# A Mamba block on eight cores: its last units by direction, its LayerNorm on positions, and column sums issued one pair of units later

## The chip, the cores and the metric

The kernel runs on the 8 cores of one Trainium2 chip. Every core runs the same program on two of the 16 images; nothing is exchanged between cores. The metric is the device time in microseconds of the slowest core. Each core has TensorE (PE in the profile), VectorE (DVE), ScalarE (ACT), GpSimd (POOL) and SyncE (SP), which issues most of the DMAs. Each engine works through its own queue in order and waits on semaphores for the others. Matrix results land in PSUM, all else lies in SBUF.

## The reference

A small attention layer is followed by a Mamba layer that runs over each image in four scan directions (as it is, columns turned, rows turned, both turned). What the change touches is the end of this:

```python
def step(state, inp):
    dt_t, B_t, C_t, u_t = inp
    dA = jnp.exp(dt_t[:, :, None] * A)
    state = dA * state + dt_t[:, :, None] * B_t[:, None, :] * u_t[:, :, None]
    y = jnp.einsum('bin,bn->bi', state, C_t)
    return (state, y)
...
y = ys.transpose(1, 0, 2) + hs * Dp
y = y * jax.nn.silu(gate)
return y @ W_out.T
...
h = x + mamba_mixer(rmsnorm(x, rms_w1), ...)
return rmsnorm(h, rms_wf)
...
o = (out[0] + out[1][:, :, ::-1] + out[2][:, ::-1] + out[3][:, ::-1, ::-1]) / 4.0
return layernorm(o, ln_w, ln_b)
```

An image has 16 x 16 = 256 positions and 64 channels, the inner width is 128, and each inner channel has 16 states.

## The kernel before

The recurrence is cut into 32 units (`UNITS`). A unit belongs to one image `b`, one half `h` (two of the four directions, 512 columns), one half of the inner channels `q`, and four of the 16 states; two states stand on the partitions beside 64 channels, and two (`PER`) lie behind each other, so that a unit is a tile of 128 x 1024. Units 0 to 7 are image 0, half 0; 8 to 15 its half 1; 16 to 31 the same of image 1. For unit `n`:

- `spread_du` (PE) puts the 64 channels' step times input on the 128 partitions of `ps_u`. It runs only where `loads()` says so, for the first unit of eight and for the odd ones, and it waits until all earlier DVE inputs have been computed from `ps_u`.
- `scan_input` multiplies it by B into the ring `x_in` of 4 buffers; on DVE, but for every fourth unit (`POOL_INPUTS`) on POOL, from a copy `du2` that ACT makes (`du_copy`).
- `decay` (ACT) writes exp(step times A) into the PSUM ring `ps_dec` of 2 buffers.
- `scan` (DVE) runs the recurrence over 1024 columns into the ring `state` of `H_RING` buffers.
- `product` (POOL) multiplies the states by C in place; for the last unit DVE does.
- `sum_states` (PE) adds the states of a pair of units into `ps_y` by matrix products with an identity matrix. It waits for both products.

After the eight units of a half, `gated` (DVE) multiplies `ps_y` by the gate, `skip` (PE) may start the next half's `ps_y`, and `hid_start` and `hid` (PE) form the residual stream of the half; `hid_squares`, `hid_mean`, `hid_log`, `hid_inverse` and `hid_norm` are its RMS norm. When both halves of an image are there, the LayerNorm follows with the channels on partitions: `out_means` (PE) centres, `out_squares` (ACT) squares and copies, `out_square` (PE) averages, `out_log` and `out_inverse` (ACT) give the inverse root, `out_norm` (DVE) multiplies, `out_final` (PE) turns to positions on partitions and applies weight and bias, and `out_copy` (ACT) copies out for the store on SP.

The order of the work is written by hand: each engine has a loop over `n` with lines such as `if n == 10: gated(0, 0)`. PE at step `n` issues `spread_du(n + 2)`, then what the step's `if`s name, then at odd `n` from 3 on `sum_states(n - 3)`. DVE at step `n` runs `scan(n)`, then `scan_input(n + 2)`, then the rest. `warm` issues products of a zero matrix, which nobody reads.

## Time and profile before

| what | value |
|---|---|
| time, median of 3 runs | 154.66 us (154.6 to 155.35) |
| time of the profiled execution | 155.74 us |
| its slowest core, first to last instruction | 153.9 us (core 3) |
| its fastest core | 149.1 us (core 5) |
| DVE busy on core 3 | 124.7 us, 81% |
| PE busy | 122.1 us, 79% |
| POOL busy | 94.8 us, 62% |
| ACT busy | 84.8 us, 55% |
| DVE `scan` | 32 of 2275 ns |
| POOL `product` | 31 of 2363 ns |
| PE `sum_states`, `spread_du` | 128 of 652 ns, 40 of 646 ns |

A matrix product of the kernel appears as two instructions, so the four products of a `sum_states` are eight. The page and the rows are of core 3 unless another core is named. Core spans differ by up to 4.8 us although all run the same instructions; what the time measures is the longest.

### The profile page before, as it was taken

What the parts mean: (1) busy time and instruction counts of PE and PEld (TensorE: products, weight loads), DVE (VectorE), ACT (ScalarE), POOL (GpSimd) and SP (SyncE); (2) the same over time, 40 slices, a digit from 0 to 9 for tenths busy, and PEclk for the clock granted to TensorE, in tenths of its full rate; (3) what the DMA queues carried; (4) which work ended last, traced back from release to release, by engine and by line L of the source; (5) the groups of instructions that cost most, each with busy time, mean ns of one, the idle gap of its engine ahead of it and who ended that gap; (6) DMA issues with size and microseconds to landing.
All of it is one profiled execution on the core that took longest, in us unless ns stands there. A gap on an engine that the chain in (4) does not pass through costs nothing.

```text
span 153.9 us, 1509 instructions; the slowest of 8 cores (149.1 to 153.9 us)
## 1 busy us (share of the span) xinstructions
PE 122.1 (79%) x410; PEld 52.4 (34%) x410; DVE 124.7 (81%) x133; ACT 84.8 (55%) x164; POOL 94.8 (62%) x55
## 2 busy tenths in 40 slices
PE   7987989939994999659986577876884889659971
PEld 7874634304331233122331112312221332216751
DVE  2170787999999999999977999999599999995111
ACT  3178797892789166954272964365445633810241
POOL 7000000004979996999996099999938999991000
PEclk9999999995999999996999999998799599999999
DMA  2910003689992999988999499993000000000000
GB/s 57 182 80 0 0 0 137 85 134 250 236 257 39 197 282 291 364 189 216 235 260 307 99 191 249 280 262 88 2 0 0 2 0 21 0 0 0 0 0 17
DMA packets 6616, 19.27 MB, mean 125 GB/s; under 512 B 1232, under 2 KB 1616, under 8 KB 6608
## 3 DMA queue, kind: packets, MB, share of 16 engines
q1 hardware_dynamic: 5456, 17.09, 45.3%
q10 hardware_dynamic: 1152, 2.10, 3.8%
q14 instruction: 5, 0.04, 0.2%
q8 instruction: 3, 0.05, 0.1%
HBM read 16.95 MB, written 2.23 MB: 125 GB/s over the span
## 4 chain that ended last, share of the span: by engine, by line
POOL 27%; PE 27%; issue 20%; ACT 12%; DMA 7%; DVE 4%; ACTq 1%; POOLq 0%; DVEq 0%
POOL state L1030 24%; PE ps_y L538 6%; PE ps_dec L395 6%; DMA c_rep<-c_stage 6%; POOL x_in L1038 3%; ACT ps_dec L858 2%; PE ps_w L502 2%; PE ps_w L481 2%; DVE state L1228 1%; PE ps_u L517 1%; DMA c_stage<-c_rows 1%; PE ps_y L528 1%; DVE x_in L1217 1%; ACT L921 1%; ACT c_rows L818 1%
## 5 line engine op out<-in xcount | busy, mean ns | idle before, releaser
L1030 POOL TENSOR_TENSOR state<-state,c_rep 128x1024 f32<-128x1024 f32 x31 | 72.2, 2363 | 33.6 <-DMA c_rep<-c_stage 33.3
L1228 DVE TENSOR_TENSOR_SCAN state<-ps_dec,x_in 128x1024 f32<-128x1024 f32 x32 | 72.4, 2275 | 0.9 <-ACT ps_dec L858 0.8
L858 ACT ACTIVATE ps_dec<-step,a_neg 128x510 f32<-128x510 f32 x60 | 38.7, 678 | 21.9 <-DVE state L1228 20.5
L538 PE MATMUL ps_y<-state,packed 128*64 128x512 f32 x128 | 33.8, 652 | 7.9 <-POOL state L1030 7.9
L1217 DVE TENSOR_TENSOR x_in<-ps_u,b_rep 128x1024 f32<-128x1024 f32 x25 | 30.0, 1203 | 3.6 <-PE ps_u L517 3.6
L517 PE MATMUL ps_u<-whole,packed 128*128 128x512 f32 x40 | 22.5, 646 | 8.8 <-DVE x_in L1217 8.8
L1038 POOL TENSOR_TENSOR x_in<-du,b_rep 128x1024 f32<-128x1024 f32 x7 | 16.5, 2356 | 10.2 <-ACT du L843 10.2
L538 PEld LDWEIGHTS ps_y<-state,packed 128*64 128x64 f32 x128 | 8.2, 144 | 29.9 <-POOL state L1030 15.4
L395 PE MATMUL ps_dec<-warm_zero 128*128 128x128 f32 x84 | 14.0, 316 | 1.1 <-DVE warm_zero L1076 1.1
L517 PEld LDWEIGHTS ps_u<-whole,packed 128*128 128x128 f32 x40 | 6.8, 196 | 21.9 <-issue 19.4
L395 PEld LDWEIGHTS ps_dec<-warm_zero 128*128 128x128 f32 x84 | 13.1, 227 | 3.1 <-DVE warm_zero L1076 1.1
L502 PE MATMUL ps_w<-whole,packed 128*128 128x512 f32 x16 | 9.6, 685 | 2.3 <-DVE whole L1188 2.2
L835 ACT ACTIVATE step<-ps_w 128x512 f32<-128x512 f32 x8 | 4.8, 594 | 10.7 <-PE ps_w L502 10.7
L866 ACT ACTIVATE hsq<-ps_w 128x256 f32<-128x256 f32 x4 | 1.5, 366 | 9.1 <-PE ps_w L555 9.1
L502 PEld LDWEIGHTS ps_w<-whole,packed 128*128 128x128 f32 x16 | 2.8, 204 | 7.7 <-DVE whole L1188 5.5
L528 PE MATMUL ps_y<-u_act,diag_d 128*128 128x512 f32 x8 | 4.9, 700 | 0.0
L481 PE MATMUL ps_w<-u_act,packed 128*128 128x512 f32 x8 | 4.9, 700 | 0.0
L790 ACT ACTIVATE soft<-soft 128x512 f32<-128x512 f32 x4 | 2.5, 630 | 3.8 <-DVE soft L1182 3.4
L809 ACT ACTIVATE b_rows<-ps_w 128x512 f32<-128x512 f32 x4 | 2.4, 596 | 4.0 <-PE ps_w L481 4.0
L1248 DVE TENSOR_TENSOR yg<-ps_y,gate 128x512 f32<-128x512 f32 x4 | 2.7, 681 | 2.1 <-PE ps_y L538 2.1
L1257 DVE TENSOR_TENSOR hnorm<-ps_w,hln 128x256 f32<-128x256 f32 x4 | 1.6, 410 | 3.2 <-ACT hln L877 3.2
L580 PE MATMUL ps_w<-osq,mean_w 128*128 128x256 f32 x4 | 1.8, 540 | 3.0 <-ACT ocen L885 3.0
(161 smaller groups left out, 134.1 us busy)
## 6 DMA issues: line engine op xcount, KB each, us to landing
c_rep<-c_stage SPq DMA_DIRECT2D x16, 512.0 KB, 11.7
b_rep<-b_stage SPq DMA_DIRECT2D x14, 512.0 KB, 10.1
b_stage<-b_rows ACTq DMA_DIRECT2D x4, 256.0 KB, 7.6
c_stage<-c_rows ACTq DMA_DIRECT2D x4, 256.0 KB, 5.9
packed<-in_packed SPq DMA_DIRECT2D x1, 875.0 KB, 6.9
packed<-in_packed SPq DMA_DIRECT2D x1, 129.0 KB, 3.0
xa<-in_x_t SPq DMA_DIRECT2D x2, 64.0 KB, 2.5
out<-ofin SPq DMA_DIRECT2D x2, 64.0 KB, 1.7
```

The lines of the kernel that those rows point to most:

```text
L395: mm(bank[:, 0:128], warm_zero[:, :], warm_zero[:, :], start=True, stop=True)
L481: mm(b_bank(b, h)[:, :], w("w_b"), u_act[b][:, half(h)], start=True, stop=True).then_inc(b_mm, 1)
L502: mm((w0 if k == q == 0 else w1)[:, :], select(q), whole[b][:, STEP, half(h)], start=True, stop=True).then_inc(step_spread, 1)
L517: mm(ps_u[:, :], select(u.q), whole[u.b][:, DU, u.cols], start=True, stop=True).then_inc(du_spread, 1)
L528: mm(ps_y[:, :], diag_d[:, :], u_act[b][:, half(h)], start=True, stop=False)
L538: last = mm(ps_y[ROWS * u.q:ROWS * (u.q + 1), :], w("ident2"), state[(n + i) % H_RING][:, m, :], start=False, stop=(u.j == STEPS - 1 and m ...
L835: f(step2[k % 2][:, q, :], (w0 if k == q == 0 else w1)[:, :], ACT.Copy).then_inc(step2_done, 1)
L858: last = f(later(ps_dec[n % 2][:, HALF * m:HALF * (m + 1)]), later(taken), ACT.Exp, scale=a_neg[:, at:at + 1])
L1030: tt(held, held, c_rep[u.k % 2][:, PER * u.j:PER * (u.j + 1), :], ALU.mult).then_inc(products, 1)
L1038: tt(x_in[n % X_RING][:, :, :], du2[u.k % 2][:, :].unsqueeze(1).broadcast_to((128, PER, HALF)), b_rep[u.k % 2][:, PER * u.j:PER * (u.j + 1 ...
L1217: v.tensor_tensor(x_in[n % X_RING][:, :, :], ps_u[:, :].unsqueeze(1).broadcast_to((128, PER, HALF)), b_rep[u.k % 2][:, PER * u.j:PER * (u. ...
L1228: v.tensor_tensor_scan(state[n % H_RING][:, :, :].rearrange("p m t -> p (m t)"), ps_dec[n % 2][:, :], x_in[n % X_RING][:, :, :].rearrange( ...
```

## The change

It has three parts. In the text, the names of the program are kept; in the changed file all line numbers are larger by some tens.

1. **The loop.** The state ring has 8 buffers instead of 6, and PE issues `sum_states(n - 5)` where it issued `sum_states(n - 3)`. `skip` moves from steps 11, 19, 27 of PE to 12, 20, 28, and `gated` from steps 10, 18, 26 of DVE to 11, 19, 27. Unit 29 has its input on POOL instead of unit 30. To make room, `sig` and `soft` are one buffer each instead of two, and `theta`, `attn` and `x2sq` share memory with `hnorm`, `soft` and `sig`.
2. **The last two units by direction.** Decays, inputs and states of units 30 and 31 are laid out direction by direction. DVE scans them in four pieces of 512 columns (30 and 31 of the first direction, then of the second). POOL takes three of the four products, DVE the last. `sum_last(0)` adds the first direction to `ps_y`, `sum_last(1)` puts the second by itself into `ps_u`. `gated(1, 1)` no longer waits for the latter; `gated_last` and `hid_last` add it.
3. **The LayerNorm on positions.** `out_centred` and `out_scaled` (PE) multiply the normed stream, as the stationary operand, by centring matrices of 64 columns, so that positions come to stand on partitions; ACT squares, DVE adds along a row (`out_variance`), ACT takes logarithm and exponential of 128 x 2 numbers, and DVE's `out_final` multiplies, adds the bias and writes the output tile.

The core of the diff:

```diff
-X_RING, H_RING = 4, 6
-POOL_INPUTS = (6, 10, 14, 18, 22, 26, 30)
+X_RING, H_RING = 4, 8
+POOL_INPUTS = (6, 10, 14, 18, 22, 26, 29)
...
         xa = each("xa", [POOLED + C, L])
-        theta = each("theta", [128, L])
+        hnorm = sb("hnorm", [128, 2, L])
+        sig, soft = sb("sig", [I, HALF]), sb("soft", [I, HALF])
+        theta = [hnorm[:, b, :] for b in range(IMAGES)]
...
-                pe.wait_ge(products, min(n + SPLIT, UNITS - 1))
-                if n + SPLIT == UNITS:
-                    pe.wait_ge(last_product, 1)
+                pe.wait_ge(products, n + SPLIT)
...
+            def sum_last(d):
+
+                if d == 0:
+                    pe.wait_ge(first_parts, 2)
+                else:
+                    pe.wait_ge(first_parts, 3)
+                    pe.wait_ge(last_part, 1)
+                for m in range(PER):
+                    for n in (UNITS - 2, UNITS - 1):
+                        u = Unit(n)
+                        last = mm((ps_y, ps_u)[d][ROWS * u.q:ROWS * (u.q + 1), L * d:L * (d + 1)], w("ident2"),
+                                  by_direction(flat(state[n % H_RING][:, :, :]))[:, m, d, :], start=(d == 1 and m == 0), stop=(m == PER - 1),
+                                  tile_position=(0, ROWS * u.q))
+                last.then_inc(sums, 1)
...
-                last.then_inc(hid_mm, 1)
+                              start=False, stop=(rows == 0 or b == 0 or h == 0))
+                if b == 0 or h == 0:
+                    last.then_inc(hid_mm, 1)
+
+            def hid_last():
+
+                pe.wait_ge(yg_last_done, 1)
+                mm(w1[C:, L:2 * L], w("w_out"), ordered(yg_last[:, :], DIRS - 1), start=False, stop=True
+                   ).then_inc(hid_mm, 1)
...
+                pe.wait_ge(hnorm_done, 2 * b + 2)
                 for k in range(CHUNKS):
-                    last = mm(w0[:, L + C * k:L + C * (k + 1)], onorm[:, 128 * k:128 * (k + 1)], w_fin[:, :],
-                              start=True, stop=True)
-                last.then_inc(ofin_mm, 1)
+                    for h in range(2):
+                        last = mm(bank[:, C * k:C * (k + 1)], hnorm[:, h, 128 * k:128 * (k + 1)], weights[:, :],
+                                  start=(h == 0), stop=(h == 1))
+                last.then_inc(counted, 1)
+
+            def out_centred(b):
+                out_means(b, w_mean, centred(b), ocen_mm)
+
+            def out_scaled(b):
+
+                if b == 1:
+                    pe.wait_ge(yg_done, 2 * IMAGES)
+                out_means(b, w_mean_ln, scaled(b), oscaled_mm)
...
                 if n == 24:
-                    out_means(0)
-                if n == 25:
-                    out_square(0)
-                if n == 27:
-                    out_final(0)
+                    out_scaled(0)
+                    out_centred(0)
                 if n == 29:
                     hid_mean(1, 0)
-                if n in (11, 19, 27):
+                if n in (12, 20, 28):
                     k = n // RUN
                     skip(k // 2, k % 2)
-                if n % SPLIT == 1 and n >= 3:
-                    sum_states(n - 3)
+                if n % SPLIT == 1 and n >= 5:
+                    sum_states(n - 5)
...
-            pe.wait_ge(scans, UNITS - 1)
-            warm(8)
-            sum_states(UNITS - 2)
+            sum_states(UNITS - 4)
+            pe.wait_ge(part_scans, 1)
+            pe.wait_ge(inputs, UNITS - on_pool(UNITS))
+            warm(6, ps_u)
+            sum_last(0)
+            sum_last(1)
             hid_start(1, 1)
-            warm(1)
             hid(1, 1)
+            hid_last()
             warm(4)
             hid_mean(1, 1)
             warm(3)
-            out_means(1)
-            warm(2)
-            out_square(1)
-            warm(2)
-            out_final(1)
+            out_centred(1)
+            out_scaled(1)
...
-                    last = f(later(ps_dec[n % 2][:, HALF * m:HALF * (m + 1)]), later(taken), ACT.Exp,
+                    into = later(ps_dec[n % 2][:, HALF * m:HALF * (m + 1)])
+                    if n >= UNITS - 2:
+                        into = by_direction(ps_dec[n % 2][:, :])[:, m, :, 1:]
+                    last = f(into, later(taken), ACT.Exp,
...
+                at_least(act, ovar_done, b)
+                f(osq[:, :, :], centred(b).rearrange("p (k c) -> p k c", k=CHUNKS), ACT.Square).then_inc(osq_done, 1)
...
+                f(oln[:, :], ovar[:, :], ACT.Ln, bias=eps[:, :], scale=1.0 / C).then_inc(oln_done, 1)
...
+                at_least(act, ofin_done, CHUNKS * b)
+                f(oinv[:, :], oln[:, :], ACT.Exp, scale=-0.5).then_inc(oinv_done, 1)
...
+            def product_part(n, d, i):
+
+                u = Unit(n)
+                pool.wait_ge(part_scans, i + 1)
+                pool.wait_ge(c_loaded[u.k % 2][u.j], 16 * (u.k // 2 + 1))
+                held = state[n % H_RING][:, d, :].rearrange("p (m t) -> p m t", m=PER)
+                tt(held, held, part(c_rep[u.k % 2][:, PER * u.j:PER * (u.j + 1), :], d), ALU.mult).then_inc(first_parts, 1)
...
+            product_part(UNITS - 2, 0, 0)
+            product_part(UNITS - 1, 0, 1)
+            product_part(UNITS - 2, 1, 2)
...
+                if n >= UNITS - 2:
+                    v.tensor_tensor(by_direction(flat(x_in[n % X_RING][:, :, :])),
+                                    ps_u[:, :].rearrange("p (d t) -> p d t", d=2).unsqueeze(1).broadcast_to((128, PER, 2, L)),
+                                    b_rep[u.k % 2][:, PER * u.j:PER * (u.j + 1), :].rearrange("p m (d t) -> p m d t", d=2),
+                                    ALU.mult).then_inc(inputs, 1)
+                    return
...
+            def scan_part(n, d):
+
+                dve.wait_ge(inputs, n + 1 - on_pool(n))
+                dve.wait_ge(decays, n + 1)
+                at_least(dve, sums, (n - H_RING) // SPLIT + 1)
+                v.tensor_tensor_scan(state[n % H_RING][:, d, :], ps_dec[n % 2][:, HALF * d:HALF * (d + 1)],
+                                     x_in[n % X_RING][:, d, :], 0.0,
+                                     ALU.mult, ALU.add).then_inc(part_scans, 1)
...
+            def gated_last():
+
+                dve.wait_ge(sums, 2 * IMAGES * STEPS + 1)
+                v.tensor_tensor(grid(yg_last[:, :]), grid(ps_u[:, L:2 * L]), grid(gate[1][:, 1, :])[:, ::-1, :], ALU.mult
+                                ).then_inc(yg_last_done, 1)
...
+                dve.wait_ge(osq_done, b + 1)
+                at_least(dve, oln_done, b)
+                v.tensor_reduce(ovar[:, :], osq[:, :, :], AX.X, ALU.add).then_inc(ovar_done, 1)
...
+                dve.wait_ge(oscaled_mm, b + 1)
+                at_least(dve, stored, 16 * b)
+                for k in range(CHUNKS):
+                    v.scalar_tensor_tensor(ofin[:, k, :], scaled(b)[:, C * k:C * (k + 1)], oinv[:, k:k + 1], w("ln_b"),
+                                           ALU.mult, ALU.add).then_inc(ofin_done, 1)
...
                 if n == 10:
+                    softplus_max(1, 0)
+                if n == 11:
                     gated(0, 0)
-                    softplus_max(1, 0)
                 if n == 11:
                     conv_times_sigmoid(1, 1)
                 if n == 14:
                     softplus_cap(1, 1)
                 if n == 15:
                     softplus_max(1, 1)
-                if n == 18:
+                if n == 19:
                     gated(0, 1)
                 if n == 20:
                     hid_norm(0, 0)
                 if n == 23:
                     hid_norm(0, 1)
                 if n == 26:
-                    out_norm(0)
+                    out_variance(0)
+                if n == 27:
                     gated(1, 0)
-            product(UNITS - 1)
+                if n == 28:
+                    out_final(0)
+            for d in range(2):
+                for n in (UNITS - 2, UNITS - 1):
+                    scan_part(n, d)
+            product_part(UNITS - 1, 1)
             hid_norm(1, 0)
             gated(1, 1)
+            gated_last()
             hid_norm(1, 1)
-            out_norm(1)
+            out_variance(1)
+            out_final(1)
```

Queue of PE around the end of the first half of image 0, from `spread_du(13)` on, before:

```order
L517 MATMUL ps_u<-whole,packed 128x512
L502 MATMUL ps_w<-whole,packed 128x512
L528 MATMUL ps_y<-u_act,diag_d 128x512
L538 MATMUL ps_y<-state,packed 64x512 x4
L481 MATMUL ps_w<-u_act,packed 128x512
L502 MATMUL ps_w<-whole,packed 128x512
L517 MATMUL ps_u<-whole,packed 128x512
```

and in the changed kernel:

```order
L536 MATMUL ps_u<-whole,packed 128x512
L521 MATMUL ps_w<-whole,packed 128x512
L555 MATMUL ps_y<-state,packed 64x512 x4
L500 MATMUL ps_w<-u_act,packed 128x512
L521 MATMUL ps_w<-whole,packed 128x512
L547 MATMUL ps_y<-u_act,diag_d 128x512
L536 MATMUL ps_u<-whole,packed 128x512
```

L517/L536 is `spread_du`, L502/L521 `spread_step`, L528/L547 `skip`, L538/L555 `sum_states`, L481/L500 `b_proj`. The sum there is of units 8 and 9 before and of units 6 and 7 now, and `skip` has gone behind the next two products.

Queue of DVE at the same place, from `scan_input(12)` on, before:

```order
L1217 TENSOR_TENSOR x_in<-ps_u,b_rep 128x1024
L1248 TENSOR_TENSOR yg<-ps_y,gate 128x512
L1188 SCALAR_TENSOR_TENSOR whole<-ps_w,packed,soft 128x512
L1228 SCALAR_TENSOR_TENSOR state<-ps_dec,x_in 128x1024
L1217 TENSOR_TENSOR x_in<-ps_u,b_rep 128x1024
L1203 SCALAR_TENSOR_TENSOR u_act<-ps_w,packed,sig 128x512
L1228 SCALAR_TENSOR_TENSOR state<-ps_dec,x_in 128x1024 x2
```

and now:

```order
L1256 TENSOR_TENSOR x_in<-ps_u,b_rep 128x1024
L1221 SCALAR_TENSOR_TENSOR whole<-ps_w,packed,soft 128x512
L1267 SCALAR_TENSOR_TENSOR state<-ps_dec,x_in 128x1024
L1256 TENSOR_TENSOR x_in<-ps_u,b_rep 128x1024
L1296 TENSOR_TENSOR yg<-ps_y,gate 128x512
L1236 SCALAR_TENSOR_TENSOR u_act<-ps_w,packed,sig 128x512
L1267 SCALAR_TENSOR_TENSOR state<-ps_dec,x_in 128x1024 x2
```

L1248/L1296 is `gated(0, 0)`, L1188/L1221 `softplus_max(1, 0)`, L1203/L1236 `conv_times_sigmoid(1, 1)`. `gated` has moved behind one scan and one input.

Queue of PE at the end, from `hid_mean(1, 0)` to `hid(1, 1)`, before:

```order
L566 MATMUL ps_w<-hsq,mean_w 128x256
L538 MATMUL ps_y<-state,packed 64x512 x8
L395 MATMUL ps_dec<-warm_zero 128x128 x8
L538 MATMUL ps_y<-state,packed 64x512 x4
L548 MATMUL ps_w<-x_1,packed 128x256
L395 MATMUL ps_dec<-warm_zero 128x128
L555 MATMUL ps_w<-yg,packed 64x256 x2
```

and now from the warm products behind `sum_states(28)` to `hid_last`, with buffer numbers:

```order
L414 MATMUL ps_u<-warm_zero 128x128 x6
L569 MATMUL ps_y<-state_6,packed 64x256
L569 MATMUL ps_y<-state_7,packed 64x256
L569 MATMUL ps_y<-state_6,packed 64x256
L569 MATMUL ps_y<-state_7,packed 64x256
L569 MATMUL ps_u<-state_6,packed 64x256
L569 MATMUL ps_u<-state_7,packed 64x256
L569 MATMUL ps_u<-state_6,packed 64x256
L569 MATMUL ps_u<-state_7,packed 64x256
L580 MATMUL ps_w1<-x2_1,packed 128x256
L587 MATMUL ps_w1<-yg_1,packed 64x256 x2
L595 MATMUL ps_w1<-yg_last,packed 64x256
```

The last sum has become two sums of 256 columns into two banks, and one product follows `hid(1, 1)`. Ahead of the warm products three sums (of units 24 to 29) now stand behind `hid_mean(1, 0)`; two stood there before.

## Rows read from the trace of the kernel before

**Rows 1.** The span and mean clock of single cores (core, span, mean granted TensorE clock).
```profile
core 3: 153.9 us, clock 0.956
...
core 5: 149.1 us, clock 0.985
```

**Rows 2.** DVE waits, core 3 timeline: start us, us, engine, line, operation, idle before and releaser.
```profile
52.75 1.23 DVE L1217 TENSOR_TENSOR x_in<-ps_u,b_rep 128x1024 f32<-128x1024 f32 x1 [0.29 <-PE ps_u L517]
...
82.34 1.22 DVE L1217 TENSOR_TENSOR x_in<-ps_u,b_rep 128x1024 f32<-128x1024 f32 x1 [0.93 <-PE ps_u L517]
...
110.72 1.23 DVE L1217 TENSOR_TENSOR x_in<-ps_u,b_rep 128x1024 f32<-128x1024 f32 x1 [1.79 <-PE ps_u L517]
```

**Rows 3.** The same view of DVE, core 5.
```profile
64.39 1.20 DVE L1217 TENSOR_TENSOR x_in<-ps_u,b_rep 128x1024 f32<-128x1024 f32 x1
...
79.10 1.22 DVE L1217 TENSOR_TENSOR x_in<-ps_u,b_rep 128x1024 f32<-128x1024 f32 x1 [0.59 <-PE ps_u L517]
```

**Rows 4.** A sum on TensorE behind a wait, timeline of core 3.
```profile
106.04 3.52 PE L538 MATMUL ps_y<-state,packed 128*64 128x512 f32 x8 [1.28 <-POOL state L1030]
```

**Rows 5.** Ten us of core 3: busy us of PE, PEld, DVE, ACT, POOL; PEclk; DMA share; GB/s.
```profile
100.00:110.00 10.00, 7.70 (x25) 2.07 (x22) 8.93 (x6) 5.87 (x11) 10.00 (x5) 0.83 0.50 137
```

**Rows 6.** TensorE around unit 11, timeline of core 5.
```profile
65.73 1.10 PE L517 MATMUL ps_u<-whole,packed 128*128 128x512 f32 x2 [1.84 <-DVE x_in L1217]
...
67.86 1.02 PE L528 MATMUL ps_y<-u_act,diag_d 128*128 128x512 f32 x2
68.81 1.94 PE L538 MATMUL ps_y<-state,packed 128*64 128x512 f32 x8
```

**Rows 7.** The last units, timeline of core 3, all engines.
```profile
123.19 1.20 DVE L1217 TENSOR_TENSOR x_in<-ps_u,b_rep 128x1024 f32<-128x1024 f32 x1
...
129.92 9.32 POOL L1030 TENSOR_TENSOR state<-state,c_rep 128x1024 f32<-128x1024 f32 x4
...
134.05 4.45 DVE L1228 TENSOR_TENSOR_SCAN state<-ps_dec,x_in 128x1024 f32<-128x1024 f32 x2
...
136.97 1.94 PE L538 MATMUL ps_y<-state,packed 128*64 128x512 f32 x8 [1.89 <-POOL state L1030]
...
138.53 1.79 DVE L1238 TENSOR_TENSOR state<-state,c_rep 128x1024 f32<-128x1024 f32 x1
...
138.84 2.05 PE L395 MATMUL ps_dec<-warm_zero 128*128 128x128 f32 x16
...
140.82 1.94 PE L538 MATMUL ps_y<-state,packed 128*64 128x512 f32 x8
...
142.80 0.69 DVE L1248 TENSOR_TENSOR yg<-ps_y,gate 128x512 f32<-128x512 f32 x1 [2.15 <-PE ps_y L538]
...
143.55 0.65 PE L555 MATMUL ps_w<-yg,packed 128*64 128x256 f32 x4
...
144.25 0.38 ACT L866 ACTIVATE hsq<-ps_w 128x256 f32<-128x256 f32 x1 [9.07 <-PE ps_w L555]
```

**Rows 8.** The output norm of the last image, timeline of core 3.
```profile
147.20 0.70 PE L573 MATMUL ps_w<-hnorm,w_mean 128*128 128x256 f32 x2 [0.21 <-DVE hnorm L1257]
...
148.72 0.67 PE L580 MATMUL ps_w<-osq,mean_w 128*128 128x256 f32 x2 [0.38 <-ACT ocen L885]
...
150.90 0.63 PE L587 MATMUL ps_w<-w_fin,onorm 65*128 65x64 f32 x4 [1.06 <-DVE onorm L1264]
151.57 0.28 ACT L901 ACTIVATE ofin<-ps_w 128x128 f32<-128x128 f32 x1 [1.25 <-PE ps_w L587]
```

**Rows 9.** Groups by line and shape, core 3: xcount, busy us, mean ns, idle before.
```profile
L1099 DVE SCALAR_TENSOR_TENSOR w_conv<-packed 128x128 f32<-128x128 f32 x4 | 1.1, 346 | 0.0
...
L1160 DVE TENSOR_REDUCE nmax<-ps_w 128x2 f32<-128x128 f32 x1 | 0.3, 292 | 0.6 <-PE ps_w L415 0.6
...
L735 ACT ACTIVATE erec<-eln 128x2 f32<-128x2 f32 x2 | 0.4, 204 | 0.1
...
L413 PE MATMUL ps_w<-pooled,theta 128*128 128x64 f32 x4 | 0.6, 262 | 0.0
```

137 lines of the change are left out of this document (59 added, 78 removed).

## The prediction

> **What bounds the kernel now.** I read the spans of the cores first. Core 3 takes 153.9 us, core 5 149.1 us, with the same instructions, and the longer one has the lower mean clock [rows 1]. So the time is that of a core that was held up in places, and a change can win by removing hold-ups as well as by removing work. Next the waits of DVE, the busiest engine: between unit 6 and the last scan it runs nearly without a gap, and where it stands still on core 3 it mostly waits for `spread_du` at the first unit of eight, 0.29 us before unit 8, 0.93 before unit 16 and 1.79 before unit 24 [rows 2]. Core 5 has 0.59 us before unit 16 [rows 3]. What PE did before shows in its own timeline: `sum_states` stood at the head of its queue waiting 1.28 us for POOL's product, then ran 3.52 us [rows 4], and `spread_du(24)` is behind it in the queue. The same sum takes 1.94 us elsewhere [rows 7]. In that stretch of 10 us the mean granted clock was 0.83 [rows 5], so part of it was granted the lower of the two levels, 1.2 GHz, and PE had stood idle right before. DVE's loop is thus at its limit except where PE's queue hands it a late input.
>
> From the last scan on there is one chain. Three POOL products after 129.92 release a sum at 136.97, 16 warm instructions follow, the last sum starts at 140.82, `gated` at 142.80, `hid` at 143.55, the squares at 144.25 [rows 7]. DVE's own last product was over at 138.53 + 1.79 = 140.32, half a microsecond before PE took it up: PE's queue is the bound there too. Then the LayerNorm goes back and forth between PE, ACT and DVE from 147.20 to 151.85 [rows 8], and the store takes the remaining 2.05 us.
>
> **Part 3, the LayerNorm.** Before: 151.57 + 0.28 - 147.20 = 4.65 us [rows 8]. Now: four products of 64 columns for `out_centred`. Two such products, of 65 rows, took 0.63 us with their end [rows 8] and four instructions of this shape have a mean of 262 ns, overlapping [rows 9]; four products should take 1.05 (bounds 0.8 and 1.3). The square over 128 x 128 is priced like the old output copy of that shape, 0.28. The row sum is like the reduction over 128 x 128, 0.29. The logarithm and exponential over 128 x 2 are 0.20 each. Two multiply-adds over 64 columns each are under the 0.35 of 128 columns [rows 9], together 0.4 (bounds 0.3 and 0.7). Five hand-overs at 0.04, as from 150.90 + 0.63 to 151.57 [rows 8], are 0.2. Sum 2.62, so 2.0 us are saved (1.5 to 2.4). `out_scaled` runs on PE meanwhile, about 1.05 us beside 1.0 us of square, row sum and logarithm, and costs nothing. The store is the same transfer.
>
> **Part 2, the last two units.** The scans keep their 2048 columns; cutting them in four adds starts, 0.1 us (0 to 0.4; no scan of 512 columns is in the trace, the two of 1024 take 4.45 [rows 7]). The time at which PE is released stays where it was, because POOL's chain is not shortened: product 29 at about 136.9, and the sum of units 28 and 29 until 138.84. Then six warm products instead of eight: 1.98 x 12/16 = 1.5, to 140.3. Each `sum_last` has half the columns of a sum, whose start to the next start is 1.87 us; with its overhead I take 1.0 (0.9 to 1.2), so both are over at 142.3. Then `hid_start` 0.6 (from 142.69 to 143.55 less a warm product), `hid` 0.6, `hid_last` 0.55: squares at 144.1, against 144.25. Finishing a direction early gains hardly anything, since `hid_last` and the second sum stand in the same PE queue: 0.1 us (-0.4 to +0.8).
>
> POOL's three half products end at 136.9 + 3 x 1.2 = 140.5 and DVE's half one starts near 138.6. How these two meet is open. In the kernel before, DVE's product needed 1.79 us for 1024 columns, where an input of 1024 columns takes 1.20 [rows 3]; POOL's last product was over at 129.92 + 9.32 = 139.24, and DVE ended 1.08 us after that [rows 7], as though it had begun only then. Taken so, DVE's half product ends 0.6 us after POOL's last, at 141.1; taken without such blocking, at 139.2. The second `sum_last` can't start before 141.3 in either case, so 0.2 us of cover are left. The Trainium skill, SBUF — State Buffer, section "Who interferes with whom", says that a DVE instruction with two SBUF inputs and a GpSimd one that reads SBUF exclude each other for a whole instruction, which agrees with these rows. The same section says that a reduction on DVE never contends here; without that, the new row sum inside the loop could wait up to one POOL product.
>
> **Part 1, the loop.** What goes: a sum issued two units later finds its products made, so PE no longer stands before `spread_du`. At unit 8 that removes 0.29 us on core 3. At unit 24 PE would run the sum about 1.3 us earlier and the 1.79 shrinks to about 0.6 when the clock is low, to nothing when it is not. The two more state buffers keep the distance: a scan still needs a sum that PE issued three steps ahead.
>
> What comes is at `gated`. On core 5, input 12 ends at 65.5 [rows 3] and `spread_du(13)` starts at 65.73 [rows 6]. Then PE has `spread_step` and the sum that `gated` needs; `skip`, 0.95 long, is no longer between, so the sum starts at 67.86 instead of 68.81 [rows 6] and ends at 69.8. DVE after input 12 has the softplus maximum (0.7, as the gate product of as many columns [rows 7]), a scan (2.2) and an input (1.1): it is at `gated` at 69.5 and waits 0.3. Before, `gated` used a sum long finished. PE then waits for DVE's `conv_times_sigmoid` behind it and has `skip` in front of `spread_du(16)` in addition: the 0.59 before unit 16 [rows 3] becomes up to 1.5, if nothing takes it up, and stays 0.6 if it falls into idle time of PE; I take 1.1, the middle. `gated(0, 1)`, with fewer products ahead of it on PE, I put at 0.15. Cost 1.0 us together. `gated(1, 0)`: input 28 ends at 124.3 [rows 7], `spread_du(29)` and the sum take PE to 127.4, DVE is there at 126.8: 0.65. Behind it stand input 30 (now DVE's), `spread_du(31)`, `hid_mean` and three sums, 5.6 us, which I get to 138.5, against the 138.84 that POOL sets: hidden with 0.3 to spare. `out_variance` and `out_final(0)` against `out_norm(0)` are +0.3 on DVE, in that count.
>
> So a core held up as core 3 was gains 0.3 + 1.2 and pays 1.0: -0.5. An undisturbed core gains about 0.4 at most and pays 1.0: +0.6. The profiled execution took 155.74 us and its core 3 153.9, so 1.84 lie around the span; the median of 154.66 is 1.1 below, a slowest core between the two kinds. I take 0 for the loop (-0.8 to +0.9). The early stretch changes by a few small DVE operations at a time when DVE waits, and by 32 KB of weights: nothing.
>
> **Sum.** In the profiled execution's terms 155.74 - 2.0 - 0.1 + 0 = 153.6, and on the median 154.66 - 2.1 = 152.5 us.
>
> **Rivals.**
> 1. *The hold-ups of the slowest core go altogether.* For it: each wait of rows 2 hangs on PE's queue behind a waiting sum or a low clock after such idling. Against: PE idles as long in total, only elsewhere. It removes 0.3 + 1.8, pays only the 0.3 at `gated` and 0.3 at unit 16: another -1.5, time 151.0.
> 2. *The waits at `gated` grow.* A sum ahead of `gated` at the low level takes 3.5 instead of 1.9 [rows 4, 7], and all of it is a DVE wait now, since the sum is issued just before. One such meeting costs 1.6, partly instead of one at unit 24: +1.1, time 153.6.
> 3. *The tail doesn't deliver.* The half product waits for all of POOL, the second sum slips, small operations cost as much as large ones (fixed cost); half of 2.0 is lost and the loop pays 0.6: 154.2. Against: the two-column operations are measured at 0.2 [rows 9].
> 4. *Slower: PE's queue at the end becomes the bound.* `spread_du(31)` now waits for a DVE input, and three sums, the warm products and both half sums follow in order without slack. Each microsecond by which input 30 is late comes through whole once 0.3 us are used up. A low clock ahead of `gated(1, 0)` (1.6), another among the three sums (1.6) and 0.7 more than forecast at the earlier places are 3.9, less the 0.3: 3.6 against the gain of 2.1, time 156.2. It decides from 2.4 us of lateness on.
>
> **Chances.** Forecast 0.52, its own range 151.6 to 153.4; rival 1 0.20; rival 2 0.16; rival 3 0.07; rival 4 0.05. Half a per cent, about what can be told from no change, is 0.8 us. Below 153.9 lie the forecast, rival 1 and most of rival 2: 0.83. Within 0.8 us: rival 3 and the rest of rival 2, 0.12. Slower: 0.05. The range takes in rivals 1 and 2 and most of 3: 150.8 to 154.2.
>
> **What would show it.** Right, if the squares of the last half start 9.5 to 10.3 us after the beginning of the last 1024 columns of scans' first piece (before: 144.25 - 134.05 = 10.2), the stretch from `out_centred` to the last `out_final` is 2.3 to 3.1 us, DVE waits 0.2 to 0.5 before `gated(0, 0)` and about 1 before unit 16, and the waits before units 8 and 24 are gone or, at a low clock, short. Part 1 is wrong if `gated` never waits, or if DVE still waits for `spread_du(24)` over 1 us at full clock. Part 3 is wrong if that stretch is over 3.5 us. The whole is wrong if the time is above 153.9 with the LayerNorm as short as forecast: then the loop or PE's last queue has taken it back.

## The result, and the profile after

The changed kernel took 155.87 us (median of 20 runs, 154.53 to 157.39), the kernel before 155.34 us in the same comparison (median of 20 runs). The ratio is 1.0103 with a 95% interval of 1.0067 to 1.0139: slower by 1%, by the medians by 0.3%. (Ratios are of fast runs alone, without those in which one die was held up or that lie over 1.5% above the kernel's fastest, and medians are of all runs, so that here the two differ by up to 1%.) The forecast was 152.5 us, with a range of 150.8 to 154.2, and it missed. The profiled execution took 154.53 us and is the shortest of the 20, while the one profiled before took 155.74. So the two profiles are compared by what stands in them, not by their times. The spans of its cores show where to look:

```profile
core 2: 150.8 us, clock 0.972
...
core 6: 152.7 us, clock 0.950
```

In the kernel before, most cores took 149.1 to 151.6 us and one 153.9 [rows 1]. Now all lie between 150.8 and 152.7. This is not one disturbed core, as in [rows 1], but a loss that every core has. All runs on record say the same: the mean of the eight spans is 151.2 us for the kernel before (52 runs) and 152.4 for the changed one (20 runs), the slowest core 153.6 and 154.1.

I cut each core's span in three: from the first scan input to the end of the last scan, from there to the squares of the last half (`hsq`), and from there to the end of the span. The table has the lowest and the highest of the eight cores, in us.

| | before | after |
|---|---|---|
| first input to the end of the last scan | 108.4 to 112.0 | 113.1 to 115.0 |
| of it, DVE's waits | 0.8 to 4.2 | 5.2 to 7.0 |
| end of the last scan to the start of the last squares | 5.73 to 5.77 | 4.00 to 4.02 |
| those squares to the end of the span | 9.65 to 9.74 | 7.87 to 7.97 |

The tail gained 3.5 us, more than the 2.1 forecast, and the loop lost 4.7 us from shortest to shortest and on the mean of the cores (3.0 from longest to longest). The loop is where the forecast said 0. The waits before the three `gated` of the loop are as large as the loss: 4.25 to 5.75 us on each core, where the kernel before has none. DVE on core 6, after (start, length, engine, line, operation, idle before it and what ended that):

```profile
122.72 1.20 DVE L1256 TENSOR_TENSOR x_in<-ps_u,b_rep 128x1024 f32<-128x1024 f32 x1
123.83 0.28 DVE L1317 TENSOR_REDUCE ovar<-osq 128x2 f32<-128x128 f32 x1
124.02 2.29 DVE L1267 TENSOR_TENSOR_SCAN state<-ps_dec,x_in 128x1024 f32<-128x1024 f32 x1
128.62 0.69 DVE L1296 TENSOR_TENSOR yg<-ps_y,gate 128x512 f32<-128x512 f32 x1 [2.31 <-PE ps_y L555]
```

`gated(1, 0)` waits 2.31 us for the sum of units 22 and 23. What PE did meanwhile, on the same core:

```profile
118.07 1.94 PE L555 MATMUL ps_y<-state,packed 128*64 128x512 f32 x8
124.06 2.04 PE L536 MATMUL ps_u<-whole,packed 128*128 128x512 f32 x2 [4.06 <-DVE x_in L1256]
126.04 2.53 PE L555 MATMUL ps_y<-state,packed 128*64 128x512 f32 x8
```

And the stretches of the same core (busy us of PE, its weight loads, DVE, ACT and POOL; then PE's granted clock, the DMA share, GB/s):

```profile
122.00:124.00 2.00, 0.00 (x0) 0.00 (x0) 2.00 (x3) 1.16 (x2) 2.00 (x2) 0.96 0.00 0
124.00:126.00 2.00, 1.94 (x2) 0.50 (x2) 2.00 (x2) 0.63 (x3) 2.00 (x2) 0.50 0.00 0
126.00:129.00 3.00, 2.56 (x9) 0.68 (x8) 0.69 (x2) 1.30 (x2) 3.00 (x2) 0.79 0.00 0
```

PE stood idle for 4.06 us until input 28 was made. Then it was granted 0.50 of its clock, the lower level of 1.2 GHz. `spread_du(29)` took 2.04 us instead of the 1.10 of [rows 6], and the sum behind it 2.53 instead of 1.94: 0.94 + 0.59 = 1.53 us more. DVE was at `gated` after one scan. The same picture stands at `gated(0, 0)` on six cores. It waits 1.69 us on cores 1 to 3 and 2.89 to 3.07 on cores 0, 4 and 6. On cores 5 and 7 it doesn't wait; there `gated(0, 1)` waits 1.92 to 1.93, where the others wait 0.28. Cores 1 and 5 in the same place of the program, PE:

```profile
66.82 1.10 PE L536 MATMUL ps_u<-whole,packed 128*128 128x512 f32 x2 [3.10 <-DVE x_in L1256]
67.75 1.45 PE L521 MATMUL ps_w<-whole,packed 128*128 128x512 f32 x2
69.13 3.16 PE L555 MATMUL ps_y<-state,packed 128*64 128x512 f32 x8
...
67.50 1.10 PE L536 MATMUL ps_u<-whole,packed 128*128 128x512 f32 x2 [3.10 <-DVE x_in L1256]
68.43 1.02 PE L521 MATMUL ps_w<-whole,packed 128*128 128x512 f32 x2
69.38 1.94 PE L555 MATMUL ps_y<-state,packed 128*64 128x512 f32 x8
```

The first three are core 1, the last three core 5. The order, the gap and the releaser are alike. On core 1 the clock falls while PE works after the gap, and the sum takes 1.2 us more. In the kernel before PE's idle time was split: 1.84 us ahead of this spread [rows 6], and more at the head of the sums, behind POOL [rows 4]. The groups of the two profile pages show both, before (the first two lines, core 3) and after (core 6). The number behind the second bar is the idle time before the group, in us:

```profile
L538 PE MATMUL ps_y<-state,packed 128*64 128x512 f32 x128 | 33.8, 652 | 7.9 <-POOL state L1030 7.9
L517 PE MATMUL ps_u<-whole,packed 128*128 128x512 f32 x40 | 22.5, 646 | 8.8 <-DVE x_in L1217 8.8
...
L536 PE MATMUL ps_u<-whole,packed 128*128 128x512 f32 x40 | 23.5, 671 | 20.6 <-DVE x_in L1256 17.1
L555 PE MATMUL ps_y<-state,packed 128*64 128x512 f32 x120 | 30.3, 633 | 0.0
```

The sums wait for nothing any more (0.0), just as the change says, and 20.6 us of idle time stand before the spreads, where 8.8 and 7.9 us stood before spreads and sums. The clock fell in this place in the kernel before too. On its core 7, before and behind `spread_du(29)`:

```profile
120.05 1.10 PE L517 MATMUL ps_u<-whole,packed 128*128 128x512 f32 x2 [1.83 <-DVE x_in L1217]
...
121.37 2.01 PE L528 MATMUL ps_y<-u_act,diag_d 128*128 128x512 f32 x2
123.31 2.65 PE L538 MATMUL ps_y<-state,packed 128*64 128x512 f32 x8
...
120.14 0.68 DVE L1248 TENSOR_TENSOR yg<-ps_y,gate 128x512 f32<-128x512 f32 x1
```

`skip` and the sum are slow there, but `gated(1, 0)` had started at 120.14 without a wait, and nobody on DVE waited for them.

The waits that answer to [rows 2, 3]: before unit 24 none on any core; before unit 8 0.26 and 0.57 us on two cores; before unit 16 0.81 us on all, where 0.59 stood on an undisturbed core. The end of the program, all engines of core 6 (answers to [rows 7, 8]):

```profile
134.22 5.42 PE L555 MATMUL ps_y<-state,packed 128*64 128x512 f32 x24
136.23 4.56 DVE L1276 TENSOR_TENSOR_SCAN state<-ps_dec,x_in 128x512 f32<-128x512 f32 x4
137.62 3.73 POOL L1071 TENSOR_TENSOR state<-state,c_rep 128x512 f32<-128x512 f32 x3
139.58 1.60 PE L414 MATMUL ps_u<-warm_zero 128*128 128x128 f32 x12
140.82 1.07 DVE L1286 TENSOR_TENSOR state<-state,c_rep 128x512 f32<-128x512 f32 x1
141.11 1.08 PE L569 MATMUL ps_y<-state,packed 128*64 128x256 f32 x8
142.04 1.08 PE L569 MATMUL ps_u<-state,packed 128*64 128x256 f32 x8
144.81 0.38 ACT L901 ACTIVATE hsq<-ps_w 128x256 f32<-128x256 f32 x1 [7.43 <-PE ps_w L595]
147.85 1.08 PE L613 MATMUL ps_w<-w_mean,hnorm 128*128 128x64 f32 x8 [0.89 <-DVE hnorm L1311]
148.97 0.28 ACT L918 ACTIVATE osq<-ps_w 128x128 f32<-128x128 f32 x1 [1.72 <-PE ps_w L613]
149.28 0.28 DVE L1317 TENSOR_REDUCE ovar<-osq 128x2 f32<-128x128 f32 x1 [1.57 <-ACT osq L918]
149.60 0.29 ACT L923 ACTIVATE oln<-ovar,eps 128x2 f32<-128x2 f32 x1 [0.35 <-DVE ovar L1317]
149.93 0.20 ACT L929 ACTIVATE oinv<-oln 128x2 f32<-128x2 f32 x1
150.16 0.47 DVE L1325 SCALAR_TENSOR_TENSOR ofin<-ps_y,oinv,packed 128x64 f32<-128x64 f32 x2 [0.60 <-ACT oinv L929]
```

From `out_centred` to the last `out_final` it is 150.16 + 0.47 - 147.85 = 2.78 us, where the kernel before needed 4.65 [rows 8].

### The profile page after: what moved, and what is told of

It reads as the page before. It is cut to its first block, busy times and chain, and to the rows that moved or that the text cites. A ratio compares the mean times of both kernels' runs of the same rounds, so it can differ in the third digit from the quotient of the medians.

```text
span 152.7 us, 1532 instructions; the slowest of 8 cores (150.8 to 152.7 us)
## 1 busy us (share of the span) xinstructions
PE 117.2 (77%) x418; PEld 51.4 (34%) x418; DVE 124.4 (81%) x137; ACT 82.9 (54%) x160; POOL 96.3 (63%) x57
## 4 chain that ended last, share of the span: by engine, by line
PE 38%; DVE 21%; issue 14%; ACT 13%; DMA 10%; SPq 1%; DVEq 1%; ACTq 0%
DVE state L1267 11%; PE ps_y L555 11%; PE ps_u L536 7%; DVE x_in L1256 7%; ACT ps_dec L893 5%; DMA b_rep<-b_stage 4%; DMA b_stage<-b_rows 3%; PE ps_w L500 3%; DMA xa<-in_x_t 2%; PE ps_w L521 2%; PE ps_dec L414 2%; PE ps_w L507 1%; PE ps_w L484 1%; PE ps_u L414 1%; PE ps_w L605 1%
## 5 line engine op out<-in xcount | busy, mean ns | idle before, releaser
L1054 POOL TENSOR_TENSOR state<-state,c_rep 128x1024 f32<-128x1024 f32 x30 | 70.0, 2358 | 35.9 <-DMA c_rep<-c_stage 32.5
L1267 DVE TENSOR_TENSOR_SCAN state<-ps_dec,x_in 128x1024 f32<-128x1024 f32 x30 | 68.2, 2282 | 0.1
L536 PE MATMUL ps_u<-whole,packed 128*128 128x512 f32 x40 | 23.5, 671 | 20.6 <-DVE x_in L1256 17.1
L555 PE MATMUL ps_y<-state,packed 128*64 128x512 f32 x120 | 30.3, 633 | 0.0
L1256 DVE TENSOR_TENSOR x_in<-ps_u,b_rep 128x1024 f32<-128x1024 f32 x23 | 27.6, 1205 | 1.4 <-PE ps_u L536 1.4
L536 PEld LDWEIGHTS ps_u<-whole,packed 128*128 128x128 f32 x40 | 6.9, 201 | 32.7 <-issue 27.1
L555 PEld LDWEIGHTS ps_y<-state,packed 128*64 128x64 f32 x120 | 7.9, 145 | 20.8 <-issue 17.3
L521 PE MATMUL ps_w<-whole,packed 128*128 128x512 f32 x16 | 9.5, 675 | 2.4 <-DVE whole L1221 2.4
L414 PE MATMUL ps_dec<-warm_zero 128*128 128x128 f32 x58 | 9.7, 318 | 1.1 <-DVE warm_zero L1111 1.1
L414 PEld LDWEIGHTS ps_dec<-warm_zero 128*128 128x128 f32 x58 | 8.9, 229 | 1.8 <-DVE warm_zero L1111 1.1
L1296 DVE TENSOR_TENSOR yg<-ps_y,gate 128x512 f32<-128x512 f32 x4 | 2.8, 692 | 5.5 <-PE ps_y L555 5.5
L547 PE MATMUL ps_y<-u_act,diag_d 128*128 128x512 f32 x8 | 5.0, 706 | 1.8 <-DVE yg L1296 1.8
L500 PE MATMUL ps_w<-u_act,packed 128*128 128x512 f32 x8 | 5.0, 718 | 1.5 <-DVE u_act L1236 1.5
L521 PEld LDWEIGHTS ps_w<-whole,packed 128*128 128x128 f32 x16 | 3.0, 207 | 8.0 <-DVE whole L1221 5.4
L1276 DVE TENSOR_TENSOR_SCAN state<-ps_dec,x_in 128x512 f32<-128x512 f32 x4 | 4.6, 1204 | 0.0
```

The costliest lines, as they stand in the source:

```text
L414: mm(bank[:, 0:128], warm_zero[:, :], warm_zero[:, :], start=True, stop=True)
L500: mm(b_bank(b, h)[:, :], w("w_b"), u_act[b][:, half(h)], start=True, stop=True).then_inc(b_mm, 1)
L521: mm((w0 if k == q == 0 else w1)[:, :], select(q), whole[b][:, STEP, half(h)], start=True, stop=True).then_inc(step_spread, 1)
L536: mm(ps_u[:, :], select(u.q), whole[u.b][:, DU, u.cols], start=True, stop=True).then_inc(du_spread, 1)
L547: mm(ps_y[:, :], diag_d[:, :], u_act[b][:, half(h)], start=True, stop=False)
L555: last = mm(ps_y[ROWS * u.q:ROWS * (u.q + 1), :], w("ident2"), state[(n + i) % H_RING][:, m, :], start=False, stop=(u.j == STEPS - 1 and m ...
```

## The experiments

Theory A: the loop's loss is part 1's, and the low clock makes it: PE, idle in one piece before a spread, runs the spread and the sum at the low level, and `gated` now waits for them. Rival B: the order alone does it, at any clock. Rival C: parts 2 and 3 have a share in it. Theory D was on unit 16: the sum ahead of `spread_du(16)` delays it. Unless said otherwise, an edit is against the changed kernel. "Ratio" is to the kernel before in the same comparison, with its 95% interval. The expectations name their theories by letters of their own, each explained where it stands.

**Part 1 alone** (e2_new_loop_old_tail). The kernel before with the ring of 8 and its shared buffers, the sums two units later, `skip` and `gated` one step later and unit 29 on POOL instead of 30:

```diff
-X_RING, H_RING = 4, 6
+X_RING, H_RING = 4, 8
...
-                    sum_states(n - 3)
+                    sum_states(n - 5)
...
-                if n == 18:
+                if n == 19:
                     gated(0, 1)
```

> The kernel before with part 1 alone: 8 state buffers, sums of the pair n - 5, skip and gated one step later, unit 29 on POOL instead of 30, shared buffers; its last units and its LayerNorm are the old ones. Theory A: slower than before by what the changed kernel lost plus its tail's gain, 2.5 to 3.5 us, ratio about 1.02, with DVE waits of 1.5 to 3 us ahead of the three gated in the loop. Theory B: less than 1 us slower. Theory C: the same as before within 0.8 us.

Measured: 158.84 us, ratio 1.0311 (1.0242 to 1.0381). `gated(0, 0)` waits 1.69 to 3.07 us on seven cores, `gated(0, 1)` 1.92 on five, `gated(1, 0)` 1.03 on one core, 2.66 on four and 4.07 to 4.09 on three. The worst loss in the study (3.1%, by the medians 2.2%) is in the part that I had put at 0. Rival C falls. Which share unit 29 on POOL has in it was not run by itself.

**Parts 2 and 3 without part 1** (e1_old_loop_new_tail). The changed kernel with the old loop, the reverse of the diff above:

> The changed kernel with the loop of before: 6 state buffers, sums of the pair n - 3, skip and gated at their old steps; the tail by direction and the LayerNorm on positions stay, and the shared buffers too. Theory A (the waits of DVE ahead of gated are what the change lost; the tail gains about 2 us): 2.0 us faster than before, ratio 0.987, no wait ahead of gated, and the waits before units 8, 16 and 24 of before are back. Theory B (holding POOL's and PE's work in other buffers and halves costs time by itself, in the loop or the tail): within 0.7 us of before or slower. Theory C (the old hold-ups at units 8 and 24 were worth as much as the new waits, so both loops are equal): as slow as the changed kernel, ratio 1.01.

Measured: 155.15 us, ratio 1.0013 (0.9925 to 1.0101). The loop is as before (108.9 to 112.3 us, no wait at its three `gated`), but the tail's gain is missing in the time. On the mean of the eight spans it is there in part: 150.0 us against 151.1 (medians of all runs). The trace has an answer for the rest, though the interval is wide. On four cores the last scan and the last squares lie 5.14 to 5.16 us apart, on the other four 6.57 to 6.81. PE of core 1 and of core 2:

```profile
134.74 1.94 PE L555 MATMUL ps_y<-state,packed 128*64 128x512 f32 x8 [2.69 <-POOL state L1053]
...
136.80 3.61 PE L555 MATMUL ps_y<-state,packed 128*64 128x512 f32 x8 [2.69 <-POOL state L1053]
```

With the old loop the sum of units 28 and 29 comes after a gap of 2.69 us. On core 2 the granted clock fell to 0.50 behind it, and the sum took 1.67 us more; last scan to squares is 1.65 longer there.

**The same with the gap filled** (e12_e1_fill_before_last). The last kernel with zero matmuls in that gap, which add zero to the sums:

```diff
+                if n == 31:
+                    fill(11)      # 22 matmuls of 128x128, zero weights, into ps_y
                 if n % SPLIT == 1 and n >= 3:
                     sum_states(n - 3)
```

> As e1_old_loop_new_tail, with 22 zero matmuls (2.6 us) in the gap of 2.7 us on PE ahead of the sum of units 28 and 29. Theory: on four of eight cores of e1 the clock fell to 0.50 there, and last scan to last squares was 6.6 to 6.8 us instead of 5.15; now 5.15 on every core, and with it the tail's gain comes whole: time 153.0, ratio to before 0.985. Rival: the fall has another cause (it comes with the load of the whole die), and half the cores show 6.6 us again: ratio 0.99 to 1.0.

Measured: 153.74 us, ratio 0.9867 (0.9791 to 0.9942). The sum takes 1.94 us (core 0):

```profile
132.34 2.72 PE L419 MATMUL ps_y<-warm_zero 128*128 128x128 f32 x22
135.10 1.94 PE L560 MATMUL ps_y<-state,packed 128*64 128x512 f32 x8
```

Seven cores have 5.14 to 5.24 us from the last scan to the squares, one 5.84. The two intervals overlap by 0.0017, so the time alone doesn't settle it; the two rows and the stretch do, in one profile of each kernel.

**Part 3 alone** (e7_layernorm_alone). The kernel before with the LayerNorm on positions (`out_centred`, `out_variance`, `out_final` and their weights); loop, last units and sums as before:

> The kernel before with the LayerNorm on positions alone (loop, ring of 6, sums and last units as before; the sigmoid and softplus buffers shared as in the changed kernel). By my working the part takes 2.0 us off the end, since nothing else stands beside it: from the last squares to the end of the span 7.9 us instead of 9.7, last scan to squares 5.75 as before, ratio to before 0.988 (time 153.3 where before stands at 155.3). Rival: a part of the 3.5 us that both tail parts give is given back elsewhere in the loop (out_scaled and out_centred on PE at step 24, variance and final product on DVE in the loop): then under 1.2 us.

Measured: 153.70 us, ratio 0.9890 (0.9871 to 0.9908). From the last squares to the end it is 7.88 to 7.98 us instead of 9.65 to 9.74. From the last scan to the squares it is 5.47 to 5.52 on five cores. On the three others it is 7.1 to 7.2, with `gated(1, 1)` waiting 3.8 to 3.9 instead of 2.15, and the sum of units 28 and 29 took 3.67 us on core 4: the low clock again. The 0.25 by which the five are below the kernel before are no gain of the tail. From the end of POOL's last product to the squares it is 5.02 us in both (134.77 to 139.79 on core 1, 134.34 to 139.36 on core 5 before). The last scan ends later against POOL, because `out_variance` and `out_final(0)` are longer than `out_norm(0)` on DVE (0.28 + 0.45 against 0.40). The part gives 1.7 us.

**The ring alone** (e11_ring_alone). The kernel before with `H_RING = 8` and the sigmoid and softplus buffers shared as in the change:

> The kernel before with the ring of 8 alone (and the buffers it shares for that): sums and gated products where they were. Theory: no scan waited for a state buffer before, so the ring gives nothing: ratio 0.998 to 1.002, gated waits 0. Rival: the buffers now shared (one sigmoid, one softplus) add waits in the prologue or the loop: first input later by 0.3 us or more, time over 156.

Measured: 155.37 us, ratio 0.9996 (0.9949 to 1.0043), no wait at the first three `gated`. The ring neither gives nor costs.

**Warm-up in the gap before `gated(1, 0)`, too long** (e4_warm_26).

```diff
+                if n == 26:
+                    warm(24, w1)
```

> The changed kernel with 24 products of the zero matrix (48 instructions, about 3 us) on PE at step 26, into a bank that nobody uses then, where PE would otherwise wait 4 us for input 28. Theory E (the low clock behind that idle time makes spread_du(29) and the sum of units 22 and 23 twice as long, and DVE pays for it at gated(1, 0)): spread_du(29) takes 1.1 instead of 2.0 us, the sum 1.9 instead of 2.5, and the wait ahead of gated(1, 0) is 0.6 instead of 2.3 us on every core; the time falls by at most 1.5 us. Theory F (the clock is low there for another reason than the idle time): both durations and the wait stay as they were.

Measured: 155.87 us, ratio 1.0103 (0.9965 to 1.0241), 4 runs. The 48 matmuls took 5.62 us, longer than the gap, so they held the spread up themselves (core 1):

```profile
117.81 5.62 PE L414 MATMUL ps_w<-warm_zero 128*128 128x128 f32 x48
123.28 1.02 PE L536 MATMUL ps_u<-whole,packed 128*128 128x512 f32 x2
124.23 1.94 PE L555 MATMUL ps_y<-state,packed 128*64 128x512 f32 x8
```

Spread and sum are at full speed, but `gated(1, 0)` waits 2.03 us on every core. The run shows that work keeps the clock up; on the time it decides nothing.

**The same, short enough** (e5_short_warm_26): `warm(15, w1)`.

> The changed kernel with one thing added: at PE's step 26, in the gap ahead of the du spread of unit 28, 30 dummy matmuls of 128x128 (15 calls), about 3.5 us by the earlier run's 48 in 5.62 us, so that they fill most of the 4.1 us gap and end before the input product that the spread waits for. Theory A (the low clock after the gap doubles spread, skip and sum, and the gated product of (1,0) waits for them): spread 1.0 instead of 2.0 us, sum 1.94 instead of 2.5 or more, wait at gated (1,0) 0.3 to 0.8 us instead of 2.3 to 2.4, time about 154.2 (1.6 us below the changed kernel's 155.9 and about level with the fastest runs of before). Rival B (the wait is one of order and is there at full clock too): the wait stays at 2 us, time unchanged.

Measured: 155.28 us, ratio 1.0016 (0.9981 to 1.0051). `gated(1, 0)` waits 0.77 us on all eight cores, instead of 2.28 to 2.42. The time is 1.1 us above the 154.2 expected, but the cores are not: the slowest core's span is 152.9 us, against 154.1 in the changed kernel (medians of all runs), 1.2 less. What is longer lies outside the spans. The time less the slowest span is 1.91 to 3.18 us in the runs of this kernel (median 2.82), where it is 1.74 to 1.87 in all others but the one with the gap filled before the last sum (1.77 to 2.66). No trace shows what it is, and the cause stays open. Two things stand against the gain within the spans: the squares came at 4.34 to 4.38 after the last scan instead of 4.01, and in this profile seven cores waited 1.50 to 1.70 at `gated(0, 0)` and all 1.92 to 1.93 at `gated(0, 1)`. In the changed kernel's profile each core had been hit at one of these two places only, with the longer warm-up four cores at both. Up to step 26 the three programs are the same, so that is how an execution falls out and not the edit's doing.

**All three gaps filled** (e9_three_fills). This tells theory A from rival B for the whole loop (by step, the number of `fill`'s products, two matmuls each):

```diff
+                fill({10: 12, 18: 11, 26: 15}.get(n, 0))
```

> The changed kernel with zero matmuls of 128x128 on PE in its three long gaps (24 after step 10, 22 after step 18, 30 after step 26: 2.9, 2.6 and 3.6 us for gaps of 3.1, 2.8 and 4.06 us); they add zero to the sums. Theory A (each gated product waits because PE, idle before, runs the spread and the sum at the low clock): the waits go to what they are at full clock, (0,0) 0, (0,1) 0.28, (1,0) 0.77 us, on every core; unit 16 keeps its 0.81; loop 110.0 to 110.8 us from first input to last scan (changed kernel 113.1 to 115.0), time about 152.6 (ratio to before 0.98). Rival: the clock falls all the same, elsewhere or at the same places, and the waits stay: time 155 or more.

Measured: 152.21 us, ratio 0.9761 (0.9686 to 0.9835). The waits on all eight cores are 0 at `gated(0, 0)`, 0.28 at `gated(0, 1)`, 0.77 at `gated(1, 0)` and 0.80 to 0.81 before unit 16. The loop takes 110.1 to 111.6 us, and the spans are 147.8 to 150.4. Core 6:

```profile
118.82 3.62 PE L419 MATMUL ps_y<-warm_zero 128*128 128x128 f32 x30
122.94 1.10 PE L541 MATMUL ps_u<-whole,packed 128*128 128x512 f32 x2 [0.51 <-DVE x_in L1262]
123.97 1.94 PE L560 MATMUL ps_y<-state,packed 128*64 128x512 f32 x8
...
125.96 0.69 DVE L1302 TENSOR_TENSOR yg<-ps_y,gate 128x512 f32<-128x512 f32 x1 [0.77 <-PE ps_y L560]
```

Nothing of the order was touched, and PE has more to do than before. The changed kernel gets 3.7 us shorter (155.87 to 152.21), and the mean of its spans 3.8 (152.5 to 148.7, medians of all runs). What the fill takes off `gated(1, 0)` on core 6 is 2.31 - 0.77 = 1.54 us, the 1.53 that the low clock had added to spread and sum. Theory A holds. Rival B keeps what is left at full clock: 0.28, 0.77 and the 0.81 before unit 16.

**`gated` one step later still** (e3_gated_later; DVE's steps 12, 20, 28, `skip` at PE's 13, 21, 29). The order is changed so that the slow sum has a scan more to hide behind:

```diff
-                if n == 27:
+                if n == 28:
                     gated(1, 0)
```

> The changed kernel with gated one more step later on DVE (12, 20, 28) and skip at steps 13, 21, 29 of PE, so that a scan lies between the issue of the sum and its use. Theory A: the waits ahead of gated (2.9, 0.3 and 2.3 us on core 6 of the changed kernel) go to under 0.5 each, and the time falls by 2 to 3 us against the changed kernel, to 1 to 2 us under before (ratio 0.985 to 0.995). Theory D (PE's queue is what is late, not DVE: the delay only moves to the next input behind spread_du, because skip and the next sums now stand behind gated): the waits reappear before units 16 and 24 and at the end, and the time stays within 0.7 us of the changed kernel (ratio 1.005 to 1.015).

Measured: 152.80 us, ratio 0.9902 (0.9853 to 0.9952). The clock still falls (the sum ahead of `gated(1, 0)` takes 3.63 us on core 1), but the `gated` waits are 0 or 0.22, once 0.95. The wait before unit 16 rises to between 1.50 and 1.78 on seven cores (0.86 on one), as theory D has it: `sum_states(8)`, after the later `skip`, stands in the queue before `spread_du(16)`. Last scan to squares is 5.28 us instead of 4.01.

**The sums behind the spread** (e6_sums_behind_spread). As the last, and:

```diff
-                if n in (13, 21, 29):
+                if n in (14, 22, 29):
                     k = n // RUN
                     skip(k // 2, k % 2)
-                if n % SPLIT == 1 and n >= 5:
+                if n % SPLIT == 1 and n >= 5 and n not in (13, 21):
                     sum_states(n - 5)
+                if n in (14, 22):
+                    sum_states(n - 6)
```

> The changed kernel with the gated products one step later (12, 20, 28, as in the run that gave 152.8 us), and the sums of units 8, 9 and of 16, 17 (with the skip terms) moved on PE behind the du spread of units 16 and 24, one step later. Theory: the 0.8 us wait of the changed kernel and the 1.5 to 1.8 us wait of that run before unit 16 are the 1.94 us sum that stands ahead of the spread; it goes to under 0.5, and gated (0,0) and (0,1) keep their sums in time. Time 151.5 (150.7 to 152.4). Rival: the hold of the deferred sums passes on to gated (0,1), or the spread waits for something else; wait before unit 16 stays above 1 us, time 152.8 or more.

Measured: 152.71 us, ratio 0.9789 (0.9752 to 0.9827). The wait before unit 16 is gone on every core. But seven cores now wait 1.42 to 1.68 us before unit 25 (at 110.6 to 112.5 us). `spread_du(25)` stands behind the moved `skip` and sum, and on these cores the low clock fell behind a gap of 2.12 us: on core 0 `spread_du(24)` took 1.85, `hid_mean` 1.06 and `skip` 1.58 us, against 1.10, 0.59 and 1.02 on core 4, which doesn't wait. The median is 1.2 us above the 151.5 expected and level with the run before (152.80), though the ratio is lower. The theory held at its own place and had not looked one spread further.

**And without the last warm-up** (e8_e6_no_last_warm). The changed kernel ends its three sums at 139.6 and then warms for 1.6 us. On core 6 the chain of work that ended last runs through this: from input 30 to `spread_du(31)` at 132.76, `hid_mean`, the three sums, the warm products and both half sums, without a gap on PE. Without the warm products:

```diff
-            warm(6, ps_u)
             sum_last(0)
```

> As e6_sums_behind_spread, and without the 12 dummy matmuls (1.6 us) ahead of the last sums by direction. Theory: where the three late sums run back to back until after the last scan, these 1.6 us stand on the path (wait of gated (1,1) 1.37 us in the earlier run): the wait goes to 0.3 or less and the time is 1.0 to 1.4 us below e6, about 150.3. Rival: PE is idle there on most cores and falls to the low clock without them, so that the last sums take 1.6 to 2 us instead of 1.03 each: no gain, or up to 1 us lost.

Measured: 151.61 us, ratio 0.9738 (0.9704 to 0.9772). The stretch from the last scan to the squares went from 5.28 to 4.67 to 4.97, as the `gated(1, 1)` wait fell to 0.38 or less. This is 2.6% below the kernel before, and 3.6% below the changed one (0.9738 / 1.0103; by the medians 2.7%). PE of core 3 has no warm-up before the last sums, and they stay at 1.08 us (three cores still wait 1.63 to 1.66 before unit 25; the expectation below calls it unit 24, and counts four cores):

```profile
131.43 5.37 PE L555 MATMUL ps_y<-state,packed 128*64 128x512 f32 x24
137.22 1.08 PE L569 MATMUL ps_y<-state,packed 128*64 128x256 f32 x8 [0.41 <-POOL state L1072]
138.80 1.08 PE L569 MATMUL ps_u<-state,packed 128*64 128x256 f32 x8 [0.50 <-POOL state L1072]
```

**That one with its four gaps filled** (e10_e8_four_fills). The three fills, and 16 zero matmuls after step 21.

> As e8_e6_no_last_warm, with such zero matmuls in the gaps after steps 10 (24), 18 (22), 21 (16) and 26 (30). Theory A: the 1.6 us wait before unit 24 that four of eight cores show in e8 (sum at low clock) goes, all cores look like e8's core 1 (span 146.3): 150.2 us, ratio to before 0.966. Rival: the wait moves, or the added matmuls delay a spread by some tenths: no gain over e8's 151.6.

Measured: 151.26 us, ratio 0.9737 (0.9688 to 0.9785): the same ratio. The loop is 0.4 us shorter on the mean of the cores (108.8 against 109.2), but the wait of `gated(1, 1)` came back on five cores (1.40 to 1.47), and four wait 0.31 to 0.35 before unit 24 and 0.79 before unit 25. The gains of filling and reordering don't add up here; the time alone doesn't say why.

## Why the prediction was wrong

**The step that failed is part 1, and in it the price of the waits at `gated`.** I wrote 0.3 for `gated(0, 0)`, 0.15 for `gated(0, 1)` and 0.65 for `gated(1, 0)`. Each was counted at full clock (the sum at 1.94 us). The run with the three gaps filled has 0, 0.28 and 0.77, so for a sum at full clock the working was right to 0.3 us at each place. The changed kernel has 1.69 to 3.07 at the first place or 1.92 at the second on every core, and 2.28 to 2.42 at the third. So the loop's term, put at 0 (-0.8 to +0.9), measured +4.7 on the mean of the cores. The difference in time between the two kernels is 3.7 us.

That the filled kernel took 152.2 and the forecast was 152.5 is in part luck. The forecast starts from the 154.66 of three runs; in the comparison with the result the kernel before took 155.34, so a gain of 2.1 is 153.2, and 0.7 us of the distance is the starting point. The filled kernel is 3.1 us below the kernel before (155.32), 1.0 more than forecast.

**The low clock had a rival of its own, at the wrong size.** Rival 2 named the mechanism (a sum at the low level ahead of `gated`, 3.5 us instead of 1.9 [rows 4, 7]) and let it happen once and in part, for +1.1. Rival 4 had it twice and 0.7 more, and gave the time 156.2, the nearest to the result, with a chance of 5%. Its path is there: the chain from input 30 through PE's queue to `hid_last`, and the 1.6 ahead of `gated(1, 0)` measured 1.54. Its other two terms are not. The three sums ran at full clock (5.42 us for 24 matmuls), and the earlier places took 1.5 to 2.9 us more than forecast instead of 0.7. That the sum came out near the result is luck.

What I overlooked stands in the working itself. The change takes the waits out of the sums and not PE's idle time out of the loop. So the idle time would gather in front of the spreads: 3.10 us instead of 1.84 before `spread_du(13)` [rows 6], 4.06 instead of up to 1.83 before `spread_du(29)`. A low clock after idling was on record in [rows 4, 5]. In the kernel before, it fell on a sum that `gated` did not yet need. Now the spread and the sum that follow the longest gap are the ones that DVE waits for. The two had to be put together: not "does the clock fall now and then", but "what does PE run right after its longest gap, and who waits for it".

**"Hidden with 0.3 to spare" was right, and too small for what came.** The forecast had 0.65 + 0.3 = 0.95 us of cover behind `gated(1, 0)`. The measure of it is the stretch from the last scan to the squares: 5.15 us where `gated(1, 0)` does not wait (old loop), 4.36 with 0.77 of wait, 4.00 with 2.03 and 4.01 with 2.31. The 0.77 is given back whole (0.79), of the longer waits 1.14. So about 1.2 us of the 2.31 reach the end. (In the kernel with `gated` later, which doesn't wait there either, the stretch is 5.28, which would make the cover 0.13 larger.) That is also why the tail gained more than it was credited with: of the 1.74 us between last scan and squares 1.14 are loss handed back, and of the other 0.60 a good half is only the last scan coming later against POOL, as in the run of part 3 alone.

**Unit 16**: 0.81 on all cores against about 1.1 forecast. **Units 8 and 24**: gone at 24 on every core, as forecast, and mostly at 8. But only two cores of eight had had over 0.2 us to gain at 24, core 3 among them (1.79 [rows 2]) and core 4 with 1.85. The signs that would have called part 1 wrong did not catch the loss: they asked whether `gated` never waits and whether `spread_du(24)` is still late. Only the 0.2 to 0.5 given for `gated(0, 0)`, among the signs of being right, was missed, with 0 or 1.69 to 3.07.

**Part 3**: 2.78 us against 2.62 forecast, since the logarithm over 128 x 2 took 0.29 (0.20 forecast) and the two multiply-adds 0.47 (0.4). Alone it gave 1.1% or 1.7 us, against 2.0. **Part 2**: forecast 0.1 (-0.4 to +0.8). Cores with nearly the same waits of DVE (0.79 to 0.81 us) give its size. From the first input to the end of the span it is 123.81 and 123.90 us in the kernel before, 122.04 with part 3 alone and 121.87 with parts 2 and 3 and the last gap filled: 1.8 us for part 3 and 0.2 for part 2. (The loop alone is 0.36 longer there, 108.77 against 108.41, which is the last scan coming later.) The squares of the changed kernel came 144.81 - 136.23 = 8.58 us after the first last-scan piece, below the 9.5 to 10.3 given for it, for the reason just told. Where `gated` does not wait, in the kernel with `gated` later, the same measure is 4.57 + 5.28 = 9.85.

**The half product against POOL.** I had left open whether DVE's product begins only when POOL is done. On core 6 it started at 140.82 while POOL's three ran to 141.35, and was over at 141.89, 0.54 us after them (0.54 to 0.56 on all eight cores). With `gated` later, where DVE is earlier against POOL, both orders occur. Core 3 and core 1:

```profile
133.39 3.76 POOL L1071 TENSOR_TENSOR state<-state,c_rep 128x512 f32<-128x512 f32 x3
135.41 2.28 DVE L1286 TENSOR_TENSOR state<-state,c_rep 128x512 f32<-128x512 f32 x1
...
134.52 4.20 POOL L1071 TENSOR_TENSOR state<-state,c_rep 128x512 f32<-128x512 f32 x3
136.56 1.02 DVE L1286 TENSOR_TENSOR state<-state,c_rep 128x512 f32<-128x512 f32 x1
```

On core 3 (and 4) DVE's 512 columns took 2.28 us and ended 0.54 after POOL's end. On core 1 and five others they took 1.02 to 1.05 and ended 1.12 to 1.15 us before it, and POOL's three took 4.2 instead of 3.72 to 3.76, as though DVE's product had gone in ahead of POOL's third. So DVE's product can go between two of POOL's, but does not always; what decides it is not shown. The Trainium skill, SBUF — State Buffer, section "Who interferes with whom", says that a DVE instruction with two SBUF inputs and a GpSimd one reading SBUF exclude each other; the trace agrees with it, as either engine is held while the other works. The same section of the Trainium skill says that a reduction on DVE does not contend; the trace agrees: `out_variance` in the loop took 0.28 us at 123.83 with POOL busy throughout (the row sum of this shape in the early stretch took 0.29 [rows 9]).

The scheme of "what would show it" worked in one respect: a time above 153.9 with the LayerNorm as short as forecast meant that the loop or PE's last queue had taken it back. It was the loop.

## What to carry to other kernels

Before an engine's wait is moved, ask where its idle time will gather, and what runs right after it: here, behind 4 us of idle time, the first ten matmuls took 1.5 us longer, and the engine that waited for them was the one that sets the time. When a consumer is moved close behind its producer, price the producer at the low clock, and leave it that much room (one scan of 2.3 us left waits of 0 or 0.22, once 0.95) or fill the gap with matmuls that end before it does. The waits removed at unit 24 (1.8 us on two cores of eight) didn't pay for those added at `gated` (4.25 to 5.75 on all). And count a shorter stretch at the end as a gain only at the same loop: here 1.14 us of it were loss handed back.

## What the runs showed of the hardware

- PE was still granted 0.96 in its idle 122 to 124 us and 0.50 in the 2 us after, when it worked again. The idle times right before a slow stretch are 1.28 us [rows 4], 1.83 (core 7 of the kernel before), 2.12, 2.69, 3.10 and 4.06 us in these runs, and behind most of them other cores kept the clock. After the 3.10 us of the changed kernel the spread took 2.05 us on three cores and 1.10 on five, and on two of these five the sum behind it was not slowed either. After its 4.06 us spread and sum together were slow on all eight.
- Zero matmuls of 128 x 128 in the gaps kept it up: 0.982 to 1.000 as a core's mean clock with three gaps filled, against 0.950 to 0.972. In the profile they held nothing up as long as they ended before the awaited event; 48 instead of 30 (5.62 us in a gap of 4.06) held the spread up by about 1.5 us.
- How often it falls varies by execution: of three programs that are alike up to step 26, one profile has a slow sum at one of the first two `gated` on each core, one at both on four of eight and one at both on seven.
- A DVE product of 512 columns and POOL's products exclude each other, in either order: 0.54 us after POOL's last one on some cores, 1.13 before its end on others, where POOL's three took 4.2 us instead of 3.7.
